# A second staging tile for the activation quantiser of a fused adaLN layer

### What does this kernel compute?

```python
x = L0_attn_x                                   # (8, 2048, 1024) f32
mod = (silu(c) @ wmod).reshape(8, 6, 1, -1)     # sa, ca, ga, sb, cb, gb
h = layernorm(x) * (1 + ca) + sa
# linear attention, 16 heads of 64
q, k, v, u = relu(h@Wq.T)/8, relu(h@Wk.T)/8, h@Wv.T, silu(h@Wu.T)
out = q @ (k.T @ v)
x = x + ga * ((srms_norm(out) * u) @ Wo.T)
h = layernorm(x) * (1 + cb) + sb
# feed-forward: int8-like quantised matmul
w_q, w_scale = round(weight / w_scale), max|weight| / 127   # per channel
x_q, x_scale = round(h / x_scale), max|h| / 127             # per token
x = x + gb * ((x_q @ w_q.T) * x_scale * w_scale.T + bias)
```

### What does the change do?

The unused tile sgn2 gives its place to a second int32 tile, xq_i2. Even chunks are rounded into xq_i, odd ones into xq_i2, and the cast reads the tile of its chunk. The rounding of chunk dc now waits for the cast of chunk dc - 2 in place of that of chunk dc - 1. The order of instructions on each engine, their sizes and all other waits are as before.

```diff
-    sgn2 = sb("sgn2", [128, TT], F32, at=U0 + 11264)
+    xq_i2 = sb("xq_i2", [128, TT], I32, at=U0 + 11264)
...
                     return e.scalar_tensor_tensor(
-                        out=xq_i[:], in0=o_bf[:, dc * TT:(dc + 1) * TT],
+                        out=(xq_i if dc % 2 == 0 else xq_i2)[:],
+                        in0=o_bf[:, dc * TT:(dc + 1) * TT],
                         scalar=half_c[:, 0:1],
                         in1=h2[:, dc * TT:(dc + 1) * TT],
                         op0=ALU.mult, op1=ALU.add)
                 return f
             w = [f"{pe}_xqv{dc}", f"{pe}_xqs"]
-            if dc:
-                w.append(f"{pe}_xqc{dc - 1}")
+            if dc >= 2:
+                w.append(f"{pe}_xqc{dc - 2}")
             sch.op("vector", xqr(), waits=w, inc=sV, event=f"{pe}_xqi{dc}")
 
             def xqc2(dc=dc):
                 def f(e):
                     return e.copy(out=ouxq[:, dc * TT:(dc + 1) * TT],
-                                  in_=xq_i[:])
+                                  in_=(xq_i if dc % 2 == 0 else xq_i2)[:])
                 return f
```

### What does the profiler show before the change?

The page is one execution under the profiler, slowest core; times in us unless marked ns, Lnnn a source line. Parts: engine busy times, 40 slices in busy tenths (PEclk is TensorE's granted clock), DMA queues, the critical chain, the costliest instruction groups (busy, mean ns, idle before and its releaser), DMA issues.

```text
span 1253.0 us, 7730 instructions; the slowest of 8 cores (1231.0 to 1253.0 us)
## 1 busy us (share of the span) xinstructions
PE 609.5 (49%) x2344; PEld 237.5 (19%) x2344; DVE 373.8 (30%) x606; ACT 282.5 (23%) x419; POOL 65.1 (5%) x68
## 2 busy tenths in 40 slices
PE   0666658029959769994104421653034620535205
PEld 0111106003424324441002100211011210202102
DVE  0000000570050210001740445154642544534552
ACT  0000000033233243233143124301243013330142
POOL 0010000000000000000000000300012000300003
PEclk9987876558969979997555755766556765757557
DMA  8487770634020000006101100201002010021001
GB/s 194 123 176 202 193 190 1 101 67 68 1 34 1 1 1 1 1 1 164 38 0 34 34 0 0 101 0 34 0 1 101 0 34 0 1 101 33 1 0 67
DMA packets 33331, 65.68 MB, mean 52 GB/s; under 512 B 2437, under 2 KB 14854, under 8 KB 33294
## 3 DMA queue, kind: packets, MB, share of 16 engines
q0 software_dynamic: 17808, 44.04, 15.9%
q1 hardware_dynamic: 15486, 21.16, 5.1%
HBM read 75.69 MB, written 8.39 MB: 67 GB/s over the span
## 4 chain that ended last, share of the span: by engine, by line
PE 43%; DVE 23%; ACT 14%; DMA 11%; issue 7%; SPq 1%; DVEq 0%; ACTq 0%; POOLq 0%; POOL 0%; PEldq 0%
PE pb L67 43%; DMA wmq<-wmod 6%; DVE h L67 3%; DVE x_fma L67 3%; ACT o_bf L67 3%; DVE ouxq L67 2%; DVE M_sb L67 2%; DVE x L67 2%; DMA bias_c<-ffn_b 2%; DVE xq_i L67 2%; DVE rowsB L67 2%; ACT h L67 2%; ACT L67 2%; DMA x_fmb<-x_fm 2%; ACT ouxq L67 2%
## 5 line engine op out<-in xcount | busy, mean ns | idle before, releaser
L67 PE MATMUL pb<-wmq,silc 128*1 128x512 f32 x192 | 101.5, 689 | 90.0 <-DMA wmq<-wmod 50.2
L67 PE MATMUL pb<-ouxq,fqT 128*128 128x512 bf16 x256 | 64.8, 421 | 73.8 <-ACT ouxq L67 73.8
L67 PE MATMUL pb<-ouxq,woT 128*128 128x512 bf16 x256 | 66.2, 427 | 5.3 <-DVE ouxq L67 5.3
L67 DVE COPY mrow<-pb 1x512 f32<-1x512 f32 x12 | 8.1, 679 | 182.4 <-PE pb L67 182.4
L67 DVE TENSOR_TENSOR h<-h,pb 128x512 f32<-128x512 f32 x64 | 41.3, 681 | 36.9 <-ACT o_bf L67 36.5
L67 ACT ACT_TABLE_LOAD x17 | 21.8, 1283 | 135.0 <-POOL amx L67 38.3
L67 ACT ACTIVATE ouxq<-x 128x4096 bf16<-128x4096 f32 x4 | 14.5, 3617 | 159.2 <-DVE x L67 159.2
L67 PE MATMUL pb<-h1a,wqT 128*128 128x512 bf16 x128 | 35.2, 443 | 31.1 <-ACT q_sb L67 31.1
L67 PEld LDWEIGHTS pb<-wmq,silc 128*1 128x1 f32 x192 | 17.0, 92 | 173.6 <-issue 173.6
L67 PEld LDWEIGHTS pb<-ouxq,fqT 128*128 128x128 bf16 x256 | 26.9, 106 | 110.7 <-issue 86.6
L67 PE MATMUL pb<-id_b,M_sb 128*128 128x128 bf16 x16 | 2.3, 301 | 93.1 <-DVE M_sb L67 93.1
(11 more groups left out here) (126 smaller groups left out, 1027.5 us busy)
## 6 DMA issues: line engine op xcount, KB each, us to landing
wmq<-wmod POOLq DMA_DIRECT2D x12, 2048.0 KB, 13.7
x_fmb<-x_fm SPq DMA_DIRECT2D x8, 1024.0 KB, 5.4
out_fm<-h SPq DMA_DIRECT2D x4, 2048.0 KB, 7.4
x_tm<-x_tm POOLq DMA_DIRECT2D x4, 1024.0 KB, 10.6
x_fma<-x_fm POOLq DMA_DIRECT2D x4, 1024.0 KB, 8.5
fwS<-ffn_w SPq DMA_DIRECT2D x1, 4096.0 KB, 25.0
wqT<-wq_t POOLq DMA_DIRECT2D x1, 2048.0 KB, 32.9
wkT<-wk_t POOLq DMA_DIRECT2D x1, 2048.0 KB, 24.9
```

The costliest lines, as they stand in the source:

```text
L67: ins = f(*a, **kw)
```

### How long did it take before?

| | before |
|---|---|
| median of 5 runs | 1255.44 us (1252.39 to 1271.64) |
| profiled execution: its time / the span of its slowest core | 1255.44 / 1253.0 us |
| spans of the 8 cores | 1231.0 to 1253.0 us |
| busy in the span: PE / PEld | 609.5 us (49%) / 237.5 us (19%) |
| busy in the span: DVE / ACT / POOL | 373.8 us (30%) / 282.5 us (23%) / 65.1 us (5%) |
| chain that ended last, by engine | PE 43%, DVE 23%, ACT 14%, DMA 11%, issue 7% |
| mean granted TensorE clock, cores | 0.715 to 0.723 of full speed |

### Did it help?

Change in run time: -0.25%.

| | before | after |
|---|---|---|
| median | 1254.91 us (80 runs) | 1252.01 us (43 runs) |
| ratio after / before | | 0.9975, 95% interval 0.9964 to 0.9986 |
| profiled execution: its time / span of its slowest core | 1255.44 / 1253.0 us | 1246.31 / 1243.7 us |
| first multiply of the loop to first feed-forward matmul, four B blocks | 13.94, 14.57, 13.94, 13.94 us | 13.28, 13.63, 13.28, 13.28 us |
| sum of the four | 56.4 us | 53.5 us |

The kernel is 0.25% faster by the ratio, which leaves out executions in which the cores of one die ran slower at a lower granted clock; the medians of all executions differ by 2.9 us. The interval stands for a gain of 1.8 to 4.5 us.

A forecast was written before the change was run, and what follows sets the result against it. The quantising loop, on the path that sets the end, was taken to become bound by VectorE alone, at 1.53 us a step. With 2.5 us taken as gain, 1255.4 - 2.5 = 1252.9 us, range 1249.5 to 1256.5.

The forecast's parts named there:

- within 0.3%: Whole kernel: the measured time differs from before by no more than 0.3%, chance 0.77.
- the step of the loop: Quantising loop of the four B blocks: rounding to next rounding falls from 1.61 us to 1.53 us.
- bound by VectorE alone: Quantising loop after the change: VectorE alone sets the step, 0.67 + 0.69 + 0.17 = 1.53 us.
- the rounding's wait for that multiply: VectorE before each rounding: 0.17 us idle, seen at chunk 0, stays; 28 x 0.17 = 4.8 us not gained.
- by the steps: Gain counted from shorter loop steps in the four B blocks: 28 x 0.085 = 2.4 us.
- by the idle rows: Gain from VectorE's 28 waits for casts: 8.1 us idle, 4.8 us stays, 3.3 us at most.
- The way to the slower side: Feed-forward bursts behind the loop: TensorE clock shifts stretch each of four by 1.6 us, to 1259.4 us; slower has chance 0.04.

### Why was the prediction right?

The prediction gave 1252.9 us with a range of 1249.5 to 1256.5 and 0.77 for "within 0.3%"; the measured median is 1252.01 us against 1254.91 us, a ratio of 0.9975 (0.9964 to 0.9986). That alone says little, since a change without any effect would have landed in that range too. What bears the prediction out is the step of the loop: forecast 1.53 us, measured 1.52. The main cause is what it named. With one int32 tile each rounding waited for the cast just before it, so rounding (0.75 us), cast (0.62 us) and two handovers ran in series, 1.61 us a step; with two tiles the step is 1.52 us, and 28 steps of the four blocks are on the path that sets the end: TensorE's idle time before the feed-forward matmuls fell from 73.8 to 70.9 us.

- **The wait was the cost.** With both tiles in place but the old wait put back, the steps were 1.62 us again, TensorE's idle time 73.8 us and the ratio 1.0005 (0.9978 to 1.0032).
- **The new bound is VectorE's own chain.** The prediction called the new step bound by VectorE alone and built it from 0.67 us (rounding to next multiply), 0.69 us (multiply) and 0.17 us (the rounding's wait for that multiply), 1.53 us; it is 1.52. The 0.17 us it read off chunk 0 of the old trace, the one place where no cast was waited for. That is why it didn't forecast the whole 0.27 us of idle time as gain. With two tiles and the multiplies put one chunk ahead, that wait too was gone, the step fell to 1.26 us and the kernel to 1236.52 us (ratio 0.9875, 0.9840 to 0.9911). The same reordering on one tile left the step at 1.62 us and the time alike (ratio 1.0013, 0.9989 to 1.0038). Each limit hid the other: the round trip through ScalarE first, VectorE's order behind it.
- **The trace's label misleads here.** After the change 27 of the idle times before a rounding are put down to ScalarE's cast, though the cast of the chunk two before, the one that is waited for, ended a step earlier, and chunk 1 waits for no cast at all. The cast of the chunk before happens to end as the next rounding starts (1205.83 + 0.62 = 1206.45 and 1206.46 us for chunk 1 of the last block). Moving each multiply one chunk ahead, with every wait for a cast unchanged, removed the idle time.
- **The size.** The prediction said 2.4 us by the steps and at most 3.3 by the idle rows, and took 2.5. Unrounded, a step went from 11.31 / 7 = 1.616 to 10.65 / 7 = 1.521 us, which is 28 x 0.095 = 2.7 us. The other 0.3 us it didn't see: in the second block one cast starts 0.3 us late in either kernel, and with two tiles the next rounding doesn't wait for it. The sum is 56.4 - 53.5 = 2.9 us. That the medians differ by 2.9 us as well is closer than they can show, as their ratio's interval stands for 1.8 to 4.5 us. Running the loop five times in each block raised the difference between one tile and two to 1455.22 - 1441.65 = 13.6 us, so it comes from the loop.
- **The way to the slower side didn't come.** The prediction feared that TensorE's clock would rise at another point and stretch each of the four feed-forward bursts by 1.6 us, to 1259.4 us in all (its terms add up to 1259.3). No row it showed gives the 1.6: its two bursts, 16.10 and 16.68 us, differ by 0.58. That their length goes with the clock the trace bears out: in the shorter one the granted clock was 0.50 (1.2 GHz) for the first 3.2 us and 1.00 from 1082 us on, in the longer one 0.50 for the first 4.6 us and 1.00 from 1232 us on, 5.6 us after its start. After the change the four bursts took 16.33, 15.51, 16.97 and 16.52 us in place of 16.02, 16.70, 16.10 and 16.68, so single ones moved by -1.2 to +0.9 us, and the sum hardly: 64.6 us of matmul time, where it was 64.8.
- **Not the change.** The profiled execution after is 9.1 us faster than that of before, and its span 9.3 us shorter. Of this 5.9 us lie ahead of the first quantising loop, 4.6 of them in VectorE's waiting in the modulation stage, where the code is the same.

On the 0.17 us, the Trainium skill ("VectorE: DVE Perf Modes", section "The DRAIN you can't avoid") says that leaving out the semaphores between chained VectorE instructions gains nothing: eight copies took the same time with a semaphore after each as with one after the last. Whether a copy in that test waited for the one before it, the section doesn't say. In the traces here such a wait costs time: from the multiply to the rounding that waits for it is 0.86 us from start to start (1204.94 - 1204.08), and 0.59 us where the rounding waits for an older multiply (1199.17 - 1198.58, with the multiplies one chunk ahead). Had the wait been as free as the semaphore in that test, the reordered loop would have stayed at 1.52 us a step; it was 1.26.

That the end of one VectorE instruction and the start of the next overlap in the timeline (the multiply starts at 1205.61, the rounding before it ends at 1204.94 + 0.75 = 1205.69) fits the Trainium skill's "Perfetto Trace Analysis" (section "DVE / Act Engine Instruction (TENSOR_ADD, Activation, etc)"): the reported end is the acknowledged write, while the next instruction may begin to read when execution is over. So a step is added up from starts, not from durations.

### What carries over to other kernels?

When a second buffer takes a wait away, look for the wait behind it: find the place in the old trace where the removed wait didn't apply (here the first chunk, 0.17 us of idle time against 0.27), and take only the difference as gain. Put an independent instruction between a producer and its consumer on the same in-order engine; here both together took 11.7 us from TensorE's waiting and the second tile alone 2.9, while the reordering alone added 1.0. A gain of some tenths of a per cent can be confirmed by repeating the loop: four runs of each five-pass kernel set the two 13.6 us apart without an overlap, where 80 and 43 runs of the kernels themselves left a gain of 1.8 to 4.5 us.

### What did the runs show of the hardware?

A wait for the instruction right before it costs VectorE 0.27 us here: from the start of the multiply to the start of the rounding behind it is 0.86 us where the rounding waits for that multiply and 0.59 us where it waits for an older one (128x512 operands both times). In the second B block, and in the kernels before and after only there, single instructions start late without a semaphore that explains it: before the change one cast waits 1.28 us for its rounding in place of 1.00, and one rounding 0.62 us in place of 0.27 (core 5 before):

```profile
923.79 0.62 ACT L67 CAST ouxq<-xq_i 128x512 bf16<-128x512 int32 x1 [1.28 <-DVE xq_i L67]
924.51 0.75 DVE L67 SCALAR_TENSOR_TENSOR xq_i<-o_bf,half_c,h 128x512 int32<-128x512 bf16 x1 [0.55 <-ACT ouxq L67]
...
926.48 0.75 DVE L67 SCALAR_TENSOR_TENSOR xq_i<-o_bf,half_c,h 128x512 int32<-128x512 bf16 x1 [0.62 <-ACT ouxq L67]
```

After the change both are still there (core 6), but the rounding behind the late cast starts on time:

```profile
917.40 0.62 ACT L67 CAST ouxq<-xq_i 128x512 bf16<-128x512 int32 x1 [1.20 <-DVE xq_i L67]
917.73 0.75 DVE L67 SCALAR_TENSOR_TENSOR xq_i<-o_bf,half_c,h 128x512 int32<-128x512 bf16 x1 [0.17 <-DVE h L67]
...
919.60 0.75 DVE L67 SCALAR_TENSOR_TENSOR xq_i<-o_bf,half_c,h 128x512 int32<-128x512 bf16 x1 [0.53 <-ACT ouxq L67]
```

A second buffer thus also absorbs a late instruction of the other engine: block 2 gained 0.94 us, the others 0.66.

The late instructions stand in the same places on all eight cores, and the trace shows what goes with them. The loop of the second block is the only one of the four in which the DMA queues move anything, two packets of the instruction queue (DMA view of core 5 before, windows 915 to 929.9 and 1063.8 to 1077.9 us, second and third block):

```profile
DMA packets 2, 0.02 MB, mean 1 GB/s; under 512 B 0, under 2 KB 0, under 8 KB 0
q14 instruction: 2, 0.02, 0.3%
...
DMA packets 0, 0.00 MB, mean 0 GB/s; under 512 B 0, under 2 KB 0, under 8 KB 0
```

One starts between 924 and 925 us and one between 926.6 and 927.6 us, each 0.1 to 1.2 us after a late instruction began (923.79 and 926.48). After the change they lie behind the late ones in the same way, between 916.9 and 918.5 us (late cast 917.40) and between 919.5 and 920.9 us (late rounding 919.60). So the late starts may belong to the fetching of instructions; that they do wasn't tested. With the multiplies one chunk ahead a cast in that block is still 0.27 to 0.29 us late, with one tile as with two, but no rounding is.
